# Causal attention of a conv/attention hybrid: 32-row score tiles, transposed second scores and 32-column value tiles

### What is the reference?

```python
t = t + _L3_attn_ref(_ln_t(t), L3_attn_w_qkv, L3_attn_w_out)
# inside, per image and head:
scores = q @ k.T / sqrt(16); scores[s > t] = -inf
attn = softmax(scores); out = attn @ v      # then heads joined, @ w_out.T
```

### What does the change do?

The attention's scores are computed twice, in other shapes, and the transposes of the exponentials fall away. q and k get a padded layout: a head now has 32 partitions (16 channels, one more row, 15 rows of zero), four heads fill 128 partitions, and an image has two such halves. The projections of q and k use zero-padded weights `wide` and so need two float32 matmuls of 256 columns each, where one was needed. A unit is now two heads with all 256 queries: SPAN = 384 columns per head, the first 128 queries against 128 keys and the other 128 against 256; there are UN = 4 units to an image.

- `score`: per head a bfloat16 mask matmul of 384 columns into a bank of its own, then one float32 matmul of 128 columns and one of 256, each on the 32 rows of the array where its head lies. `top_of` (DVE) takes the maxima in two reductions (128x256 and 128x512) and writes them into the head's 17th row position of `peak`.
- `turn_peak` transposes `peak` (4 transposes) onto the bank of q, and `lower` (DVE, 512 columns) adds it to q: row 17 of each head in `qm` is then the maximum. k has -1 in that row, from the bias `minus` of its copy, so a product of k and qm is the score minus the maximum.
- `rescore`: the same work as `score` with k stationary and qm moving, so that keys lie on partitions. `exp` (ACT) reads 128x768 straight from the two banks.
- `weigh`: v of a head in 32 columns (16 channels, a column of ones, zeros) is stationary, the exponentials move (256 and 128 columns), and the four heads of a half use four sets of 32 columns of the array. Twice per image.
- `drain` (ACT) copies the result of 512 columns, `turn_back` (4 transposes) turns it, `o_norm` divides as before.
- POOL's `spread`, `turn_e`, both `back` copies and DVE's subtraction are gone. The scores' two banks are now both written by each unit, as are those of `rescore`, so there is one buffer where there were two.
- The loop over images and `timetable` are gone: every engine's order is written out over iterations i from -2, and all 16 images are unrolled. `take_late` now runs four tiles at a time at the end of the iterations -1 to 3, and the normalization of the late tiles is finished in iteration 4. ACT, DVE and PE wait for all constants before their first image.

```diff
+LATE_AT = 3
+SIDE = 32
+QUADS = P // SIDE
+HALVES = NH // QUADS
+UN = 4
+SPAN = T + P
+ETS = 4
...
+        wide = s.sb("c_wide", [P, 2, HALVES, QUADS, SIDE])
...
+        q = s.sb("c_q", [P, 2, HALVES, T])
+        qm = s.sb("c_qm", [P, 2, HALVES, T])
+        k_ = s.sb("c_k", [P, 3, HALVES, T])
+        vx = s.sb("c_vx", [P, 3, 2, NH, SIDE])
+        peak = s.sb("c_peak", [P, 2, 2, HALVES, QUADS, SIDE])
+        e = s.sb("c_e", [P, ETS, 2, SPAN])
+        os = s.sb("c_os", [P, HALVES, T])
...
+        ps_s = s.ps("c_ps_s", [P, 2, 512])
+        ps_e = s.ps("c_ps_e", [P, 2, 512])
+        ps_q = s.ps("c_ps_q", [P, 512])
+        ps_k = s.ps("c_ps_k", [P, 512])
...
+            pool.memset(mask[:].rearrange("p a b c -> p (a b c)"), 0.0).then_inc(const, 1)
+            pool.memset(vx[:].rearrange("p a b c d -> p (a b c d)"), 0.0).then_inc(const, 1)
+            pool.memset(minus[:], 0.0).then_inc(const, 1)
+            pool.memset(peak[:].rearrange("p a b c d e -> p (a b c d e)"), 0.0).then_inc(const, 1)
+            pool.memset(wide[:].rearrange("p a b c d -> p (a b c d)"), 0.0).then_inc(widened, 1)
+            pool.wait_ge(const, 5)
+            pool.memset(vx[:].rearrange("p a b c d -> p (a b c) d")[:, :, HD], 1.0).then_inc(const, 1)
+            for n, (step, up) in enumerate(((-1, 1), (1, -1))):
+                diagonal = mask[:, n, 0:3:2, :]
+                pool.affine_select(out=diagonal, in_=diagonal, compare_op=ALU.is_ge, fill=-1e30, base=0,
+                                   pattern=[[0, 2], [step, P]], channel_multiplier=up).then_inc(const, 1)
+            for j in range(QUADS):
+                pool.affine_select(out=minus[:], in_=minus[:], compare_op=ALU.not_equal, fill=-1.0, base=-(SIDE * j + HD),
+                                   pattern=[[0, 1]], channel_multiplier=1).then_inc(const, 1)
+                pool.wait_ge(const, 9 + j)
+            pool.wait_ge(widened, 1)
+            pool.wait_ge(w_in, 48)
+            for n in range(2):
+                pool.tensor_copy(wide[:, n, :, :, 0:HD],
+                                 wqk_s[:, n * C:(n + 1) * C].rearrange("p (a j d) -> p a j d", a=HALVES, d=HD)).then_inc(widened, 1)
...
+            def top_of(b, u):
+                half, pair = heads(u)
+                dve.wait_ge(scored, UN * b + u + 1)
+                if b >= 2 and u == 0:
+                    dve.wait_ge(peak_turned, b - 1)
+                for tile in range(2):
+                    dve.tensor_reduce(peak[:, b % 2, tile, half, pair[0]:pair[1] + 1, HD],
+                                      ps_s[:, :, 0:P] if tile == 0 else ps_s[:, :, P:SPAN], AX.X, ALU.max).then_inc(peaked, 1)
...
+            def lower(b):
+                dve.wait_ge(peak_turned, b + 1)
+                if b >= 2:
+                    dve.wait_ge(rescored, UN * (b - 1))
+                dve.wait_ge(q_out, b + 1)
+                dve.tensor_tensor(qm[:, b % 2].rearrange("p a t -> p (a t)"), q[:, b % 2].rearrange("p a t -> p (a t)"),
+                                  ps_q[:], ALU.add).then_inc(lowered, 1)
...
+                if 0 <= i + 1 <= LATE_AT + 1:
+                    for n in range(LATE // (LATE_AT + 2) * (i + 1), LATE // (LATE_AT + 2) * (i + 2)):
+                        take_late(n)
...
+            def score(b, u):
+                half, pair = heads(u)
+                n = UN * b + u
+                if u == 0:
+                    pe.wait_ge(q_out, b + 1)
+                    pe.wait_ge(k_out, b + 1)
+                if n:
+                    pe.wait_ge(peaked, 2 * n)
+                for i in range(2):
+                    pe.matmul(ps_s[:, i, 0:SPAN], ident_b[:], mask[:, 0].rearrange("p a b -> p (a b)"), start=True, stop=False)
+                for tile in range(2):
+                    for i, j in enumerate(pair):
+                        rows_of = slice(SIDE * j, SIDE * j + SIDE)
+                        at = P if tile else 0
+                        last = pe.matmul(ps_s[:, i, at:at + P * (tile + 1)], q[rows_of, b % 2, half, tile * P:(tile + 1) * P],
+                                         k_[rows_of, b % 3, half, 0:P * (tile + 1)], start=False, stop=(tile == 1))
+                last.then_inc(scored, 1)
+            def turn_peak(b):
+                pe.wait_ge(peaked, 2 * UN * (b + 1))
+                if b + 1 < B:
+                    pe.wait_ge(q_out, b + 2)
+                for half in range(HALVES):
+                    for tile in range(2):
+                        last = pe.transpose(ps_q[:, half * T + tile * P:half * T + (tile + 1) * P],
+                                            peak[:, b % 2, tile, half].rearrange("p j d -> p (j d)"), keep.ident[:])
+                last.then_inc(peak_turned, 1)
+            def rescore(b, u):
+                half, pair = heads(u)
+                n = UN * b + u
+                if u == 0:
+                    pe.wait_ge(lowered, b + 1)
+                if n:
+                    pe.wait_ge(exped, n)
+                for i in range(2):
+                    pe.matmul(ps_e[:, i, 0:SPAN], ident_b[:], mask[:, 1].rearrange("p a b -> p (a b)"), start=True, stop=False)
+                for c in range(2):
+                    for i, j in enumerate(pair):
+                        rows_of = slice(SIDE * j, SIDE * j + SIDE)
+                        at = T if c else 0
+                        last = pe.matmul(ps_e[:, i, at:at + T - P * c], k_[rows_of, b % 3, half, c * P:(c + 1) * P],
+                                         qm[rows_of, b % 2, half, c * P:T], start=False, stop=(c == 1))
+                last.then_inc(rescored, 1)
+            def weigh(b, half):
+                pe.wait_ge(exped, UN * b + 2 * half + 2)
+                if half == 0:
+                    pe.wait_ge(v_out, b + 1)
+                    if b:
+                        pe.wait_ge(drained, b)
+                for c in range(2):
+                    for j in range(QUADS):
+                        n = UN * b + 2 * half + j // 2
+                        at = T if c else 0
+                        last = pe.matmul(ps_o[SIDE * j:SIDE * (j + 1), half * T + c * P:(half + 1) * T],
+                                         vx[:, b % 3, c, QUADS * half + j, :], e[:, n % ETS, j % 2, at:at + T - P * c],
+                                         start=(c == 0), stop=(c == 1))
+            def turn_back(b):
+                pe.wait_ge(drained, b + 1)
+                pe.wait_ge(k_out, min(b + 3, B))
+                for tile in range(2):
+                    for half in range(HALVES):
+                        at = (tile * HALVES + half) * P
+                        last = pe.transpose(ps_k[:, at:at + P], os[:, half, tile * P:(tile + 1) * P], keep.ident[:])
+                last.then_inc(back_turned, 1)
...
+            for i in range(-2, B + 3):
+                now, before, last_but_one = 0 <= i < B, 0 <= i - 1 < B, 0 <= i - 2 < B
+                if now:
+                    score(i, 0)
+                if before:
+                    turn_peak(i - 1)
+                if last_but_one:
+                    weigh(i - 2, 1)
+                if now:
+                    score(i, 1)
+                if 0 <= i + 1 < B:
+                    turn_x(i + 1)
+                if before:
+                    rescore(i - 1, 0)
+                if last_but_one:
+                    turn_back(i - 2)
+                if now:
+                    score(i, 2)
+                if before:
+                    rescore(i - 1, 1)
+                if 0 <= i + 1 < B:
+                    project(i + 1)
+                if now:
+                    score(i, 3)
+                if before:
+                    rescore(i - 1, 2)
+                    weigh(i - 1, 0)
+                if last_but_one:
+                    turn_o(i - 2)
+                if before:
+                    rescore(i - 1, 3)
+                if last_but_one:
+                    project_o(i - 2)
```

More of the change, by code:

```diff
@@ L2023, in causal_attention, with heads @@
         block = ctx.enter_context(nc.Block())
[L2025 to L2031, removed]
+        CONSTS = 12
+        def heads(u):
+            half, pair = divmod(u, 2)
+            return half, [2 * pair, 2 * pair + 1]
         @block.sync
@@ L2052, in _ @@
[L2052 to L2061, removed]
@@ L2177, in norm_late, with take_late @@
-            def norm_late(b, i, u, early):
-                if isinstance(b, int) and UN * b + i == LATE:
+            def take_late(n):
+                j = EARLY + n
+                for k in range(TOPK):
+                    dve.wait_ge(fetched[n // LOT % 2][k], 16 * (n // LOT // 2 + 1))
+                    if n or k:
+                        dve.wait_ge(taken, TOPK * n + k)
+                    dve.scalar_tensor_tensor(keep.t[:, j, :], rows[:, n // LOT % 2, n % LOT, k, :], m.weight[:, k, j:j + 1],
+                                             keep.t[:, j, :], ALU.mult, ALU.add).then_inc(taken, 1)
+                dve.wait_ge(taken, TOPK * (n + 1))
```

(28 more changed lines are left out.)

303 lines of the change are left out of this document (133 added, 170 removed).

### Where does the old version spend its time?

One profiled execution on the slowest core, in us unless ns is written; L12 is line 12 of the kernel. 1 busy time (PEld: TensorE's weight loads), 2 busy tenths in 40 slices (PEclk: granted clock), 3 DMA queues, 4 the chain that ended last, 5 costly groups with the idle time before them and its releaser, 6 DMA issues. The chain is left out here.

```text
span 1609.4 us, 30797 instructions
## 1 busy us (share of the span) xinstructions
PE 1183.4 (74%) x8969; PEld 960.6 (60%) x9000; DVE 928.7 (58%) x2702; ACT 676.1 (42%) x1493; POOL 595.8 (37%) x705
## 2 busy tenths in 40 slices
PE   4468869888977656749999927899999740079992
PEld 3367434545666544449999925677777640078991
DVE  7654986625687355325555548776767550056774
ACT  3422745645555324436666612333333310055651
POOL 5500340355645205723434322021112007746660
PEclk9679989999999757869999967999999755589995
DMA  2279011000000251111111121000000201112225
GB/s 71 52 118 155 16 41 26 13 12 8 9 2 2 80 236 46 53 38 47 49 46 47 44 81 40 1 1 0 0 0 0 85 34 53 53 49 60 65 59 162
DMA packets 91143, 78.60 MB, mean 49 GB/s; under 512 B 21808, under 2 KB 84016, under 8 KB 89776
## 3 DMA queue, kind: packets, MB, share of 16 engines
q1 hardware_dynamic: 81072, 56.98, 13.7%
q0 software_dynamic: 9984, 20.53, 3.8%
HBM read 44.29 MB, written 33.18 MB: 48 GB/s over the span
## 5 line engine op out<-in xcount | busy, mean ns | idle before, releaser
L1785 PE MATMUL m_eps_up<-m_ext,m_w_up 128*128 128x128 f32 x1856 | 238.2, 279 | 1.1 <-DVE m_w_up L1832 0.7
L1751 POOL DMA_INDIRECT ys_scratch<-m_yout,m_xin x152 | 159.1, 1047 | 204.1 <-DVE m_yout L1853 149.4
L1785 PEld LDWEIGHTS m_eps_up<-m_ext,m_w_up 128*128 128x128 f32 x1856 | 222.2, 194 | 4.4 <-issue 2.0
L1806 ACT ACTIVATE m_w_up<-m_up 128x512 f32 x152 | 95.8, 630 | 193.5 <-PEq L1578 142.2
L1606 POOL DMA_INDIRECT xs_scratch<-m_xn,m_slot x128 | 122.8, 959 | 114.9 <-POOLq L1373 44.1
L1795 PE MATMUL m_eps_y<-m_w_down,m_ht 128*128 128x128 f32 x1216 | 161.4, 276 | 0.6 <-DVE m_ht L1845 0.5
L1795 PEld LDWEIGHTS m_eps_y<-m_w_down,m_ht 128*128 128x128 f32 x1216 | 148.7, 193 | 1.0 <-DVE m_ht L1845 0.7
L1775 PE MATMUL m_eps_x<-ident,m_xin 128*128 128x128 f32 x152 | 44.1, 291 | 139.6 <-DMA m_xin<-xs_scratch 139.2
L2060 POOL TENSOR_TENSOR c_kx<-c_k,head 128x2048 f32<-128x2048 f32 x16 | 57.6, 3603 | 229.4 <-ACT c_k L2083 229.4
L2087 ACT ACTIVATE c_e<-c_e 128x512 f32<-128x512 f32 x96 | 60.4, 630 | 187.3 <-DVE c_e L2136 187.3
L1826 DVE COPY m_ext<-m_eps_x 128x128 f32<-128x128 f32 x152 | 42.7, 281 | 129.3 <-PE m_eps_x L1775 126.9
(11 more groups left out here) (317 smaller groups left out, 2607.1 us busy)
## 6 DMA issues: line engine op xcount, KB each, us to landing
xs_scratch<-empty SPq DMA_DIRECT2D x20, 516.0 KB, 11.1
m_xin<-xs_scratch SPq DMA_DIRECT2D x152, 64.5 KB, 1.8
m_y<-ys_scratch SPq DMA_DIRECT2D x22, 256.0 KB, 5.2
m_up<-in_m_gate SPq DMA_DIRECT2D x2, 2048.0 KB, 14.4
m_up<-in_m_up SPq DMA_DIRECT2D x2, 2048.0 KB, 19.2
m_down<-in_m_down SPq DMA_DIRECT2D x2, 2048.0 KB, 23.7
a_q_in<-q_scratch SPq DMA_DIRECT2D x80, 32.0 KB, 1.7
c_rows<-ys_scratch SPq DMA_DIRECT2D x10, 256.0 KB, 3.1
```

Source lines behind the costliest of these rows:

```text
L1751: pool.indirect_dma_start(ys_dram, bass.IndirectOffsetOnAxis(xin[:, u, C:C + 1].bitcast(U32), 0), yout[:, u, :], None).then_inc(stored[u], 16)
L1785: last = pe.matmul(ps[u % 2][:, k * P:(k + 1) * P], w[:, u % 2, k * P:(k + 1) * P], xt[:, u % 2, :], start=True, stop=True)
L1806: act.activation(w_up[0][:, u % 2, :], m.up[0][:, e, :], ACT.Copy).then_inc(placed[0], 1)
```

### How fast was the old version?

| | us |
|---|---|
| median of 3 runs (1606.83 to 1615.15) | 1610.93 |
| the profiled execution | 1611.11 |
| its span, first to last instruction | 1609.4 |
| mean granted TensorE clock, as a share of 2.4 GHz | 0.859 |
| causal attention in it, from the barrier before to the barrier after (955.5 to 1277.2) | 321.7 |

### Faster or slower?

The edit saved 1.4% of the run time.

The changed kernel takes 1588.38 us, median of 4 runs (1584.30 to 1589.66), against 1611.22 (1606.83 to 1615.15) beside it: a ratio of 0.986, 95% interval 0.983 to 0.990. That is 22.8 us less; 1584 was forecast. The profiled execution took 1584.30.

What follows compares the result with a forecast made beforehand. PE was taken as the bound: streams 12.7 us, switches 3.5 and waits 0.1 make 16.3 an image against 17.74; with beginning, late tiles and drain, 27 us less than 1611.1, so 1584, range 1562 to 1622.

Steps and rivals of the forecast that it cites:

- The bound: Middle of the attention: PE is the bound, busy 183.5 of 195.3 us; an image falls from 17.74 to 16.3 us.
- Overlap of the row tiles: score and rescore: two heads on different 32-row sets overlap fully, 0.64 us a unit instead of 1.28.
- Switches: PE, changes of array shape: 19 an image, 0.2 into or out of row tiles, 3.5 us in all.
- DVE and ACT covered: Per image DVE 7.6 us and ACT 6.4, under PE's 16.2; waits covered by as little as 0.2, 0.1 added.
- Beginning: Before the first score: constants +3, projections at half clock +1.7, first kx product (3.6) gone; first score still about 969.
- Images 0 and 1: First two images of the attention: 17 us with nothing beside image 0, then 18 with 1.7 added for late tiles.
- Late normalization: Normalization of the late tiles holds DVE and ACT once in iterations 3 and 4: +2.7 us.
- End: Image 15 without a projection 14.1 us, then pure drain: four open rescores 10.7 and the final chain 6.4.
- Sum: Whole attention: ends at 1249.8 instead of 1277.2, 27 us less, so the kernel takes 1584 us.
- Rival 1: score and rescore: row tiles overlap only in part, +27 to +40 us, so 1611 to 1624; chance 0.14.
- Rival 2: score and rescore: row tiles do not overlap at all, 1.28 us a unit, +82 us, 1662; chance 0.13.
- Rival 3: Row-tile units: clock falls to 1.2 GHz for all of them, PE doubles there, over 1720 us; chance 0.03.

Runs made afterwards that it cites:

- head by head: Changed kernel with a unit's four float32 matmuls in score and rescore issued all of one head, then all of the other, instead of alternating: 1592.82 us.

### Why was the prediction right?

- **The bound.** Right for the middle: images 4 to 14, where PE was the bound before, took 195.3 us and take 179.7, 15.6 of the 22.8 us. The first four took 82.0 and take 74.8, another 7.2. There PE was busy for only 65.4 of 78 us before, so that part did not come out of PE's stream alone; it was not split further. The beginning up to the first score and the end are within 0.3 us of what they were.
- **Overlap of the row tiles,** taken from 32-column tiles. Right and the decisive step: unit 1.28, no overlap would be 1.93, shown by taking the overlap away. No row of the kernel before showed a row tile, so this was a step from columns to rows that could have failed.
- **Switches.** 16.24 less the streams' 12.7 is 3.5, the forecast 3.5 for 19 switches. In detail the entry into row tiles costs 0.21 (0.2 was taken), the step from row tiles to masks 0.1 (0.2 taken) and to a transpose 0.15. A unit was therefore 1.28, not 1.35. All that is not a unit took 6.0 us an image, where its streams are 5.0: the transposes, `weigh` and the projections cost the 0.6 more that the eight units cost less. That the two errors cancel is chance. The Trainium skill (TensorEngine Tiling (Array Packing), Key Properties) says that a change of tiling mode drains the array; the 0.1 us by which a group in these rows holds PE beyond its stream ahead of a change agrees. Sharing the switches paid.
- **DVE and ACT covered.** Right: 6.85 and 6.2 an image (7.6 and 6.4 forecast), no wait of PE over 0.2 in the middle.
- **Beginning.** Right within a microsecond: first score 12.6 us after the stage's start, 13.5 forecast (955.5 to 969). But one short operation of DVE was longer while POOL's memsets ran. DVE's timeline, changed kernel first, then the kernel before:

```profile
957.59 2.74 DVE L674 TENSOR_SCALAR norm_var<-norm_mv 128x12 f32<-128x12 f32 x1
```

```profile
956.55 0.73 DVE L674 TENSOR_SCALAR norm_var<-norm_mv 128x12 f32<-128x12 f32 x1
```

  2.74 against 0.73: I had said that POOL would no longer stretch DVE. No run takes the memsets away, so that they are the cause is not shown. PE had to wait for POOL's constants until 962.8 anyway, so it cost nothing.
- **Images 0 and 1.** The step that failed: 17 and 18 forecast, 18.5 and 23.8 measured, so I gave them 7.3 us too little. I wrote that four tiles of 4.2 on DVE fit under 16.3. They fit in sum, but stand in one block ahead of a reduction; that was 4.7. And I priced the lower clock only in image 0, not what image 0's gaps do to image 1. Filling them gave back 3.9 and 7.4.
- **Late normalization.** 2.7 forecast, 1.1 measured (17.37 against 16.24). Images 2 to 14 as a whole took 212.2 instead of 214.6.
- **End.** 31.8 us, 31.2 forecast.
- **Sum.** 298.9 us of attention, 294.3 forecast; a gain of 22.8 instead of 27. Had images 0 and 1 taken what I gave them, the gain would have been 30: their 7.3 us were in part made up by images 2 to 14. The median 1588.38 is 4 over the forecast. That the profiled execution took 1584.30, the forecast to 0.3, is luck: it is the fastest of the four, and 4.0 us of its gain lie outside the attention.
- **Rivals.** Rival 1 fell: head by head made no difference, two heads' passes start 6 ns apart, and the overlap was worth the whole 0.65. Rival 2's pace was right to 1 us in 83; the kernel that has no overlap took 1808.65, not 1662, because the clock fell too. Rival 3 did not come about: the middle stayed at 1.00. Only in the kernel that had both scores on one set of rows at a time did the clock fall in the middle while PE was never idle.

### What carries over to other kernels?

Small float32 matmuls that lie on different sets of 32 rows or 32 columns cost here as much as those of one set (0.64 us of streams for two sets of rows, for four, and for four of columns), so put as many sets as there are between two changes of the array's shape; the changes are then the price, 0.3 us for in and out of row tiles. Price a stage's images one by one where neighbours are missing: a queue that fits in sum can still stand ahead of the one instruction that PE waits for, and gaps on PE can cost more than their own length through the lower clock behind them: 1.73 us of waiting made an image 7 us longer. Once PE's slack is taken out, the next wait is the one that the slack had covered; move that step in the same edit.

### What did the hardware show that I had not expected?

- The mean granted clock fell to 0.57 to 0.60 for 300 us with PE busy all the time, when all score matmuls used one set of 32 rows at a time. With half of them on two sets it stayed at 1.00 (139.60 of 140 us busy). Busy time alone did not tell the two apart; what else does stays open.
- A single wait of 1.73 us in a busy stream was followed by the lower clock, and made an image 7 us longer. At the same place the changed kernel waits 1.06 us, and its clock stays at 1.00.
- 23 mask matmuls whose result nobody reads made the kernel faster, by 11 us in images 0 and 1 by the traces (37.6 to 26.3). The ratios with and without them, 0.978 and 0.982, have overlapping intervals and say so less sharply; the clock in the windows is plain.
- Four sets of rows in 0.87 us: two units' passes as fast as one unit's, 128-column weight loads included.
